# Expert blocks written out instead of looped, and one read of the expert number per block on TensorE

## The edit

`blocks` runs every step as written-out code, with fixed block numbers, on all five engines. On TensorE `weights_of`, called twice in a step (once for block b ahead of the transposes, once for block b-1), is replaced by `read_expert(b + 1)`, called once in a step between the up matmuls and the turn; the register is kept for the step after, and the address of each slice of a weight is formed from it at the matmul. The matmuls, their order and the semaphores are as before.

```diff
@@ -260,18 +260,10 @@
                 return [(room, c * F, F) for c, room in enumerate(rooms[n])]
             return [(w13_raw[:], 0, F2)]
 
-        def blocks(engine, step):
-
-            first, last = 3, NBLK - 4
-            for b in range(first):
+        def blocks(step):
+
+            for b in range(NBLK + 1):
                 step(0, b)
-            with engine.Fori(0, (last - first) // 4) as i:
-                for c in range(first, first + 4):
-                    step(i * 2, c)
-            for b in range(last, NBLK + 1):
-                step(0, b)
-
-        assert (NBLK - 7) % 4 == 0
 
         block = ctx.enter_context(nc.Block())
 
@@ -400,7 +392,7 @@
                     own(sp, s_sp_here)
                     rows_scatter(j, c)
 
-            blocks(sp, load_rows)
+            blocks(load_rows)
             sp.wait_ge(s_add, 16 * NBLK)
             sp.wait_ge(s_store_x1, 16 * B)
             sp.wait_ge(s_zeroed, 32)
@@ -581,7 +573,7 @@
 
             act.wait_ge(s_XG, 1)
             nc.scalar.activation(xgT_hi[:].rearrange("p k d -> p (k d)"), XG[:, 0:D], ACT.Copy).then_inc(s_xgh, 1)
-            blocks(act, expert)
+            blocks(expert)
 
         @block.gpsimd
         def _(pool):
@@ -703,7 +695,7 @@
                         out=out[:, :], out_offset=bass.IndirectOffsetOnAxis(ap=tab_s[:, q, 0:1], axis=0),
                         in_=y[:, q, :], in_offset=None, compute_op=ALU.add).then_inc(s_add, 16)
 
-            blocks(pool, expert)
+            blocks(expert)
 
         @block.vector
         def _(dve):
@@ -930,7 +922,7 @@
                     v.tensor_tensor(hT_lo[:].rearrange("p k c -> p (k c)"), HT[:],
                                     hT_hi[:].rearrange("p k c -> p (k c)").bitcast(F32), ALU.subtract).then_inc(s_hTl, 1)
 
-            blocks(dve, expert)
+            blocks(expert)
 
         @block.tensor
         def _(pe):
@@ -1121,71 +1113,65 @@
             pe.wait_ge(s_acc, NS * B + 1)
             t.matmul(M[:, 0:NE], ones_b[:], so_far[:], start=True, stop=True).then_inc(s_CNT, 1)
 
-            def turn_tokens(j, c):
-                pe.wait_ge(s_gath[c % 2], 16 * (j + c // 2 + 1))
+            def turn_tokens(b):
+                pe.wait_ge(s_gath[b % 2], 16 * (b // 2 + 1))
                 for k in range(KD):
-                    w = t.transpose(XG[:, k * P:(k + 1) * P], xg[:, c % 2, k * P:(k + 1) * P], ident[:])
+                    w = t.transpose(XG[:, k * P:(k + 1) * P], xg[:, b % 2, k * P:(k + 1) * P], ident[:])
                 w.then_inc(s_XG, 1)
 
-            def weights_of(j, c):
-
-                e = pe.value_load(meta[0:1, 0, bass.ds(2 * j + c, 1)], min_val=0, max_val=NE - 1)
-                return e * (KD * F2), e * (KF * D)
+            expert_of = {}
+
+            def read_expert(b):
+
+                expert_of[b] = pe.value_load(meta[0:1, 0, b:b + 1], min_val=0, max_val=NE - 1)
 
             pe.wait_ge(s_meta, 1)
             pe.wait_ge(s_scat, 16 * NS * TOP * B)
-            first_at = weights_of(0, 0)[0]
+            read_expert(0)
             keep_busy(SC, 64)
-            turn_tokens(0, 0)
+            turn_tokens(0)
             keep_busy(SC, 24)
             pe.wait_ge(s_lo, NE * KD)
 
-            def up(dst, w13_at, column):
-
-
-                first = True
-                for x_part, w_part in ((xgT_hi, w13_hi), (xgT_hi, w13_lo), (xgT_lo, w13_hi)):
+            def up(dst, e, column):
+
+                for n, (x_part, w_part) in enumerate(((xgT_hi, w13_hi), (xgT_hi, w13_lo), (xgT_lo, w13_hi))):
                     for k in range(KD):
-                        w = t.matmul(dst[:], x_part[:, k, :], w_part[:, bass.ds(w13_at + (k * F2 + column), F)],
-                                     start=first, stop=(x_part is xgT_lo and k == KD - 1))
-                        first = False
+                        w = t.matmul(dst[:], x_part[:, k, :], w_part[:, bass.ds(e * (KD * F2) + (k * F2 + column), F)],
+                                     start=(n == 0 and k == 0), stop=(n == 2 and k == KD - 1))
                 return w
 
-            def expert(j, c):
-                b = 2 * j + c
-                cur = not isinstance(b, int) or b < NBLK
-                if cur:
-                    w13_at = first_at if isinstance(b, int) and b == 0 else weights_of(j, c)[0]
-                if not isinstance(b, int) or b >= 1:
-                    w2_at = weights_of(j, c - 1)[1]
+            def down(e, b):
+
+                for n, (h_part, w_part) in enumerate(((hT_hi, w2_hi), (hT_hi, w2_lo), (hT_lo, w2_hi))):
+                    if h_part is hT_lo:
+                        pe.wait_ge(s_hTl, b + 1)
+                    for k in range(KF):
+                        w = t.matmul(Y[:, 0:D], h_part[:, k, :], w_part[:, bass.ds(e * (KF * D) + k * D, D)],
+                                     start=(n == 0 and k == 0), stop=(n == 2 and k == KF - 1))
+                return w
+
+            for b in range(NBLK + 1):
+                if b >= 1:
                     pe.wait_ge(s_h, b)
                     for k in range(KF):
                         w = t.transpose(HT[:, k * P:(k + 1) * P], h[:, k * P:(k + 1) * P], ident[:])
                     w.then_inc(s_HT, 1)
-                if cur:
-
+                if b < NBLK:
                     pe.wait_ge(s_xgl, b + 1)
                     at_least(pe, s_silu, b)
-                    up(G, w13_at, 0).then_inc(s_G, 1)
+                    up(G, expert_of[b], 0).then_inc(s_G, 1)
                     at_least(pe, s_h, b)
-                    up(U, w13_at, F).then_inc(s_U, 1)
-                if not isinstance(b, int) or b + 1 < NBLK:
-                    turn_tokens(j, c + 1)
-                if not isinstance(b, int) or b >= 1:
-
+                    up(U, expert_of[b], F).then_inc(s_U, 1)
+                if b + 1 < NBLK:
+                    read_expert(b + 1)
+                    turn_tokens(b + 1)
+                if b >= 1:
                     pe.wait_ge(s_hTh, b)
                     at_least(pe, s_y, b - 1)
-                    if isinstance(b, int) and b == 1:
+                    if b == 1:
                         pe.wait_ge(s_w2lo, NE)
-                    for n, (h_part, w_part) in enumerate(((hT_hi, w2_hi), (hT_hi, w2_lo), (hT_lo, w2_hi))):
-                        if h_part is hT_lo:
-                            pe.wait_ge(s_hTl, b)
-                        for k in range(KF):
-                            w = t.matmul(Y[:, 0:D], h_part[:, k, :], w_part[:, bass.ds(w2_at + k * D, D)],
-                                         start=(n == 0 and k == 0), stop=(n == 2 and k == KF - 1))
-                    w.then_inc(s_Y, 1)
-
-            blocks(pe, expert)
+                    down(expert_of[b - 1], b - 1).then_inc(s_Y, 1)
```

## The computation

```python
x = x + attention(layernorm(x), ctx_1024)      # Wq, Wk, Wv, Wo with biases, one head of 256
x_flat = layernorm(x).reshape(2048, 256)
topk_logits, topk_idx = top_k(x_flat @ moe_router, 2)          # of 8 experts
topk_weights = softmax(topk_logits)
expert_ids = topk_idx.reshape(4096)
sort_idx = argsort(expert_ids)
x_sort = x_flat[token_ids[sort_idx]]
group_sizes = bincount(expert_ids, length=8)
w13_out = ragged_dot(x_sort, moe_w13, group_sizes)             # 256 -> 2 x 512
gate, up = split(w13_out, [512], axis=-1)
hidden = silu(gate) * up
out_dispatch = ragged_dot(hidden, moe_w2, group_sizes)         # 512 -> 256
out_flat = zeros.at[token_ids_sort].add(out_dispatch * w_sort[:, None])
x = x + out_flat
```

## Where the time went without the edit

| | |
|---|---|
| median of 3 runs | 379.46 us (377.73 to 383.93) |
| the profiled execution | 383.21 us, span 381.4 us |
| PE busy | 314.1 us, 82% |
| POOL, ACT, DVE busy | 184.4, 166.8, 159.3 us |
| PE transposes of h (L1163) | 24.4 us busy, 10.4 us idle just before them, 9.4 of it "issue" |
| PE turn, up, down | L1127, L1149, L1184 |
| PE busy from 252.5 to 274 us | 20.26 of 21.50 us, granted clock 1.00 |

### One profiled run, no edit

How to read it: one execution, slowest core, us unless ns; L and a number is a source line. 1 busy time by engine, 2 the same in 40 slices (tenths; PEclk the granted TensorE clock), 3 DMA queues, 4 the chain that set the end, 5 groups by cost and what they waited for, 6 DMA issues and landing times.

```text
span 381.4 us, 7472 instructions
## 1 busy us (share of the span) xinstructions
PE 314.1 (82%) x1885; PEld 268.1 (70%) x1886; DVE 159.3 (42%) x471; ACT 166.8 (44%) x354; POOL 184.4 (48%) x198
## 2 busy tenths in 40 slices
PE   5999996795896701999989899999999989999860
PEld 4888886583775701888878688888787878888750
DVE  1354973535665797453323233323333333323220
ACT  2597875444643646233333333343333333334320
POOL 3244565828645780544444544544445544545321
PEclk9699998889696955899999999999999999999995
DMA  7757686895779730113333233323333233323321
GB/s 195 258 195 246 216 264 57 222 139 162 163 167 242 205 50 30 30 30 56 58 42 55 42 55 42 55 43 54 51 47 54 44 55 42 54 43 55 44 28 14
DMA packets 42823, 37.20 MB, mean 98 GB/s; under 512 B 15954, under 2 KB 38740, under 8 KB 42804
## 3 DMA queue, kind: packets, MB, share of 16 engines
q1 hardware_dynamic: 34292, 26.71, 29.3%
q0 software_dynamic: 8512, 10.26, 16.7%
HBM read 27.22 MB, written 9.73 MB: 97 GB/s over the span
## 4 chain that ended last, share of the span: by engine, by line
PE 39%; DMA 23%; issue 16%; POOL 9%; DVE 5%; SPq 3%; ACT 2%; POOLq 1%; ACTq 0%; DVEq 0%
PE bank L1149 12%; PE bank L1184 10%; DMA out_dram<-y,tab_s 8%; DMA xg<-xn_dram,tab_g 6%; POOL token_table L626 5%; DMA tab_g<-token_table 3%; PE bank L1163 3%; DMA token_table<-entry,slot 3%; DMA x_ln<-in_x_dram 3%; PE bank L1069 2%; PE bank L943 2%; PE bank L988 2%; POOL rstd L613 2%; PE bank L1127 2%; PE bank L1083 2%
## 5 line engine op out<-in xcount | busy, mean ns | idle before, releaser
L702 POOL DMA_INDIRECT out_dram<-y,tab_s x39 | 61.7, 1582 | 48.8 <-ACT y L579 40.5
L680 POOL DMA_INDIRECT xg<-xn_dram,tab_g x39 | 39.9, 1022 | 77.0 <-DMA tab_g<-token_table 46.7
L930 DVE TENSOR_TENSOR hT_lo<-bank,hT_hi 128x512 fp32r<-128x512 f32 x39 | 27.0, 692 | 77.8 <-ACT hT_hi L566 77.8
L1149 PE MATMUL bank<-w_hi,xgT_hi 128*128 x156 | 52.1, 414 | 0.0
L924 DVE TENSOR_TENSOR h<-h,bank 128x512 f32<-128x512 f32 x39 | 26.8, 688 | 56.7 <-PE bank L1149 56.7
L1149 PE MATMUL bank<-w_hi,xgT_lo 128*128 x156 | 49.3, 396 | 0.0
L1149 PE MATMUL bank<-w_lo,xgT_hi 128*128 x156 | 48.9, 394 | 0.0
L579 ACT ACTIVATE y<-bank,tab_s 128x256 f32<-128x256 f32 x39 | 18.5, 474 | 47.2 <-PE bank L1184 25.5
L626 POOL DMA_INDIRECT token_table<-entry,slot x32 | 32.1, 1003 | 12.5 <-issue 8.2
L570 ACT ACTIVATE h<-bank 128x512 f32<-128x512 f32 x39 | 23.3, 597 | 29.5 <-PE bank L1149 29.5
L1149 PEld LDWEIGHTS bank<-w_hi,xgT_lo 128*128 128x128 f32 x156 | 29.3, 188 | 7.0
(11 more groups left out here) (156 smaller groups left out, 571.5 us busy)
## 6 DMA issues: line engine op xcount, KB each, us to landing
w_raw<-in_L_ffn_moe_w_dram SPq DMA_DIRECT2D x18, 512.0 KB, 6.0
x_ln<-in_x_dram SPq DMA_DIRECT2D x8, 256.0 KB, 3.1
c_turn<-in_ctx_dram SPq DMA_DIRECT2D x8, 256.0 KB, 4.5
c_val<-in_ctx_dram SPq DMA_DIRECT2D x8, 256.0 KB, 5.7
x_res<-in_x_dram SPq DMA_DIRECT2D x8, 256.0 KB, 6.0
out_dram<-x SPq DMA_DIRECT2D x8, 256.0 KB, 6.3
xn_dram<-xn SPq DMA_DIRECT2D x8, 256.0 KB, 6.0
w_raw<-in_L_ffn_moe_w_dram SPq DMA_DIRECT2D x4, 256.0 KB, 4.8
```

Of the source, the lines that this page charges most:

```text
L680: g.indirect_dma_start(out=xg[:, q, :], out_offset=None, in_=xn_dram[:, :], in_offset=bass.IndirectOffsetOnAxis(ap=tab_g[:, q, 0:1], axis= ...
L702: g.indirect_dma_start(out=out[:, :], out_offset=bass.IndirectOffsetOnAxis(ap=tab_s[:, q, 0:1], axis=0), in_=y[:, q, :], in_offset=None, c ...
L930: v.tensor_tensor(hT_lo[:].rearrange("p k c -> p (k c)"), HT[:], hT_hi[:].rearrange("p k c -> p (k c)").bitcast(F32), ALU.subtract).then_i ...
L1149: w = t.matmul(dst[:], x_part[:, k, :], w_part[:, bass.ds(w13_at + (k * F2 + column), F)], start=first, stop=(x_part is xgT_lo and k == KD ...
```

## A guess before measuring

It took the loop through the DMAs, 21.45 us per four blocks against TensorE's 19.6, as the bound; 1.10 us less in each of eight passes is 8.8 us, discounted by a quarter to 6.5 us: 373 us, range 366 to 380.

## Measured

The kernel now needs 2.9% less time.

The changed kernel takes 367.94 us, median of 10 runs (366.16 to 370.78), and the kernel before 380.64 us, median of its 10 (375.76 to 387.69). The ratio is 0.971, with a 95% interval of 0.9662 to 0.9757: 3% faster. Three of the ten runs before took over 1.5% longer than the fastest of them and are left out of the ratio; the other seven have a median of 379.46 us, so the gain is some 11 us and not the 12.7 us between the two medians of ten. The profiled execution took 367.7 us, span 366.0 us.

A forecast was written before the change was run, and what follows sets the result against it.

The forecast's parts named there:

- within 2%: Whole kernel: the case that the time changes by at most 2% either way, chance 0.54; faster by over 2% had 0.40.
- register reads in front of the transposes: TensorE, expert stage: two reads of the expert number cause a 0.55 us gap ahead of the transposes; one read should remove it.
- SyncE's loop: SyncE, first register read to table load: 2.46 us looped, 1.91 us written out, so 0.55 us less per four blocks.
- one such gap lies on the loop per four blocks: Expert stage: of the 0.55 us gaps ahead of the transposes, one per four blocks counts on the loop through the DMAs.
- the path through the DMAs: Expert stage, from turn through store, row numbers, table load and gather to next turn: sets the end, 21.45 us per four blocks.
- The discount of a quarter: Taken off the 8.8 us sum, as the moved read may return as a smaller gap ahead of the turn; leaves 6.5 us.
- The fetch of written-out code: Rival: fetching 32 written-out blocks costs TensorE 0.4 us more each than gained, 392 us; slower by over 2% had 0.06.

## Afterwards

### Why the prediction came out as it did

The time forecast as likeliest was 373 us, the range 366 to 380 us; measured were 367.94 us, in the lower quarter of that range. The direction and the two holds that it named (register reads in front of the transposes, SyncE's loop on the way to the next gather) stand. The gain was forecast at 6.5 us and is some 11 us by the ratio of 0.971, and "within 2%" had been held likelier than the 3% that came. The terms are to blame in this order.

**The main cause of the measured gain is that two holds on the expert stage go together: TensorE's second read of the expert number in every step, and the hardware loops, SyncE's above all.** Either alone gives 1%. With everything written out and the two old reads the kernel took 377.77 us (ratio to the kernel before 0.9905). With TensorE's new code and the other four engines still looped it took 377.69 us (0.9906). With both it takes 367.94 us (0.9710), so each half is worth 2.0 points, some 7.4 us, once the other is in place. The piece measured most cleanly is the second read: with everything written out, two reads ahead of the transposes gave 377.77 us, 196.7 us of them in the expert stage (first transposes of h to the last), and one read in that same place 369.65 us (0.9721) and 188.7 us. A read keeps TensorE's sequencer for 0.7 us, and that time shows wherever the array has less work left than that. One confound remains: TensorE's new code also takes TensorE out of its loop, and one read with TensorE still looped was not tried.

**The step that failed: "one such gap lies on the loop per four blocks", added to SyncE's loop along one path.** The prediction held that the path through the DMAs (store, SyncE's row numbers, table load, gather) set the end, that only the gap which this path crossed would count, and that the period could not fall below 20.35 us for four blocks. That priced the reads at 0.55 us times eight, 4.4 us, whatever else was done. Measured, TensorE's new code is worth 3.6 us with the other engines looped, close to that price, and the new reads are worth 7.4 us with everything written out. In the trace before, 17 gaps with 12.7 us by the weight loads stood ahead of the transposes, about two per pass of the loop (four blocks) and not one: some behind a late gather, others behind a turn of TensorE's own loop, which the prediction did not count (7 gaps, 5.6 us). In the changed kernel all of them are gone, the average of four blocks is 20.0 us, and the waits at the turn of the tokens have hardly grown (6.1 us before, 6.5 us after).

Why the halves give more together than apart (11 us against 3.6 and 3.6) is argued and not shown. With TensorE at 19.6 us for four blocks and the path at 20.9 us once its own gap is out, the two are so close that shortening one leaves much of the other's time standing: with TensorE's gaps gone but the other engines looped, the waits of the turn for the gather rose from 6.1 to 13.0 us. The surplus itself is only just clear of the noise, some 4 us with about 3 us either way by the intervals, and the stages, one profile each, don't show it.

**SyncE's loop: right in mechanism, open in size.** Forecast were 0.55 us per pass, 4.4 us in all, from 2.46 us in the loop and 1.91 us in the written-out blocks. In the changed kernel it is 1.91 us. With TensorE's new code in and SyncE written out as well, three engines still looped, the stage fell from 195.0 to 192.5 us, the time from 377.69 to 372.45 us and the ratio from 0.9906 to 0.9736, which is 6.5 us. So the size is somewhere from 2.5 to 6.5 us. What the loops of GpSimd, ScalarE and VectorE add to it (0.9736 to 0.9710) is within the noise.

**The discount of a quarter, for the moved read coming back ahead of the turn: not needed.** The kernel with one read ahead of the transposes and the one with it behind the up matmuls can't be told apart (0.9721 and 0.9710), and neither has a gap ahead of the transposes that no engine explains. One read of 0.7 us fits into the lead that the sequencer has in either place. With two reads behind the up matmuls something like it did show: 373.32 us (0.9809), and the turn waited 9.5 us where it waits 6.5 us with one. Without the discount the sum would have been 8.8 us, 371 us or so, which makes up half of what was missed.

**The fetch of written-out code, the rival that made it slower: not seen.** The instruction packets went from 19 to 34, TensorE's undisturbed step stayed at 4.88 us, and with two reads the stage is the same whether TensorE is still looped or written out like the rest (196.3 and 196.7 us).

Left open: writing out the other four engines next to the new reads is worth 7.4 us by the ratio and 4.8 us by the stage. In the single profiles the part ahead of the expert stage, which no kernel here changes, ends between 159.6 and 166.3 us, and no one engine's loop sorts these numbers. Whether code there runs differently was not tried.

### What to carry to other kernels

A register read from SBUF is work of the engine's sequencer, and in these traces it was free only while the engine's queue held more work than the read took. Count the reads per step, set them against the lead that the sequencer has at that place, and do away with the second one before moving the first: with one read, its place made no difference. Where two paths of nearly the same length feed each other, a gap off the chain of waits counts as well: add up all the gaps of the engine over the stage (here 12.7 us) as the upper end of the range, not only those that the chain crosses. Expect either half of such a change to show little by itself (1% each here, 3% together), and don't drop one for that. And look at the bookkeeping of engines that only issue DMAs, when their issues feed that path: SyncE's loop, some 0.5 us per pass, cost the stage 2.5 us by one profile each.

### What the runs showed of the hardware

- A read of one number from SBUF into a register took 0.30 us on TensorE's sequencer (median of 78 reads before; 0.29 to 0.60 us) and 0.27 us on SyncE's, and was followed by 0.15 us of register work; two in a row started 0.7 us apart.
- TensorE's sequencer started its reads 2.4 us ahead of the transposes where nothing held it (251.1 us for 253.53 us), and after a late gather 0.8 us before the array ran out of work (247.3 us, work until 248.07 us), which was too little for two reads.
- A turn of the loop cost SyncE 0.5 us (first loop instruction 238.77 us, next wait 239.24 us) in the path to the next table load. On TensorE the longest gaps ahead of the transposes (up to 1.28 us, against 0.65 us at most with written-out code and the same two reads) stood right behind a turn of the loop, and the stage as a whole was no longer for it (196.3 and 196.7 us). The compare-and-branch took 208 ns on TensorE and 45 ns on SyncE by the median. The Trainium skill (Advanced Engine Details and Errata, Control Flow Timing) has some 108 ns for it; the measurements here lie on both sides of that figure, and they decide.
